# Attention in fp32: row sums of the first two key tiles from one strip of ones, after an addition on VectorE

**Profile.** How to read it: one execution, slowest core, us unless ns; L and a number is a source line. 1 busy time by engine, 2 the same in 40 slices (tenths; PEclk the granted TensorE clock), 3 DMA queues, 4 the chain that set the end, 5 groups by cost and what they waited for, 6 DMA issues and landing times. The chain is left out here.

```text
span 1933.8 us, 27243 instructions
## 1 busy us (share of the span) xinstructions
PE 1798.7 (93%) x10349; PEld 1347.6 (70%) x10349; DVE 1164.6 (60%) x2041; ACT 752.9 (39%) x1425; POOL 371.0 (19%) x289
## 2 busy tenths in 40 slices
PE   3899999999999999999994899999999999999997
PEld 2555555555555555655773898998898988998995
DVE  3767666676767676587774644655384646566531
ACT  2254444444444444443331433432253423443320
POOL 1133322323233233223001011111111101111001
PEclk9899999999999999999995899999999999999999
DMA  6454544354545443444544552433252423433200
GB/s 212 132 137 132 148 117 133 107 144 121 158 121 143 117 130 84 129 129 133 170 150 115 176 182 79 138 108 126 66 160 77 138 75 113 126 117 126 89 22 33
DMA packets 127994, 237.43 MB, mean 123 GB/s; under 512 B 16712, under 2 KB 21448, under 8 KB 127825
## 3 DMA queue, kind: packets, MB, share of 16 engines
q1 hardware_dynamic: 120144, 214.36, 37.0%
q0 software_dynamic: 7712, 21.09, 3.5%
HBM read 176.35 MB, written 71.63 MB: 128 GB/s over the span
## 5 line engine op out<-in xcount | busy, mean ns | idle before, releaser
L780 DVE TENSOR_REDUCE top<-score_bank 128x1 f32<-128x512 f32 x512 | 347.5, 687 | 274.8 <-PE score_bank L554 274.4
L682 ACT ACTIVATE prob<-turn_bank 128x512 f32<-128x512 f32 x512 | 301.1, 597 | 401.7 <-PE turn_bank L565 401.0
L424 POOL TENSOR_SCALAR prob<-prob 128x2048 f32<-128x2048 f32 x128 | 244.2, 1908 | 589.0 <-ACT prob L682 589.0
L1300 ACT ACTIVATE gel<-up_bank,b1s 128x384 f32<-128x384 f32 x256 | 148.9, 582 | 437.4 <-PE up_bank L1167 437.3
L554 PE MATMUL score_bank<-ks,qs 96*128 96x512 f32 x512 | 232.8, 456 | 35.1 <-DVE top L780 20.7
L1399 DVE CAST hh<-gel 128x768 fp32r<-128x768 f32 x128 | 72.2, 564 | 261.7 <-ACT gel L1300 260.1
L554 PEld LDWEIGHTS score_bank<-ks,qs 96*128 96x128 f32 x512 | 98.6, 193 | 171.9 <-issue 103.9
L565 PE MATMUL turn_bank<-qs,ks 97*128 97x512 f32 x512 | 206.8, 404 | 1.5 <-DMA qs<-shift_dram 1.5
L1167 PE MATMUL up_bank<-gTh,w1l 128*128 128x256 f32 (+1 forms) x1024 | 181.6, 299 | 12.7 <-issue 12.5
L1167 PE MATMUL up_bank<-gTl,w1h 128*128 128x256 f32 (+1 forms) x1024 | 180.5, 298 | 0.0
L1167 PE MATMUL up_bank<-gTh,w1h 128*128 128x256 f32 (+1 forms) x1024 | 180.5, 298 | 0.0
(11 more groups left out here) (238 smaller groups left out, 2419.1 us busy)
## 6 DMA issues: line engine op xcount, KB each, us to landing
w1s<-in_L_ffn_w SPq DMA_DIRECT2D x32, 1024.0 KB, 5.0
w2s<-in_L_ffn_w SPq DMA_DIRECT2D x32, 1024.0 KB, 5.2
qs<-parts_q SPq DMA_DIRECT2D x96, 256.0 KB, 4.0
ks<-parts_k SPq DMA_DIRECT2D x96, 256.0 KB, 4.8
xn<-in_x SPq DMA_DIRECT2D x8, 1024.0 KB, 6.3
parts_q<-qh SPq DMA_DIRECT2D x32, 256.0 KB, 2.1
parts_q<-ql SPq DMA_DIRECT2D x32, 256.0 KB, 2.2
parts_k<-kh SPq DMA_DIRECT2D x32, 256.0 KB, 2.8
```

Of the source, the lines that this page charges most:

```text
L424: pool.tensor_scalar(prob[n % QUADS][:], prob[n % QUADS][:], 1.0, EXP_FLOOR, ALU.min, ALU.max).then_inc(clipped, 1)
L682: act.activation(prob[n % QUADS][:, j, :], turn_bank[u % 2][:], ACT.Exp).then_inc(exp_done, 1)
L780: dve.tensor_reduce(top[g % 2][:, n:n + 1], score_bank[s % 2][:], AX_X, ALU.max).then_inc(top_done, 1)
L1300: act.activation(gel[f % 2][:, half * HALF:(half + 1) * HALF], up_bank[n % 2][:, 0:HALF], ACT.Gelu, bias=b1s[:, c * FT + f:c * FT + f + 1] ...
```

**Starting point.**

- time, median of 3: 1936.61 us (1935.03 to 1937.86)
- profiled execution: 1935.74 us, its span 1933.8 us
- PE busy (TensorE): 1798.7 us, 93% of the span
- DVE busy (VectorE): 1164.6 us, 60%
- ACT busy (ScalarE): 752.9 us, 39%
- POOL busy (GpSimd): 371.0 us, 19%
- mean granted TensorE clock: 0.966 of full speed

**Reference program.**

```python
q = (query @ Wq + bq).reshape(B, Nq, H, D).transpose(0, 2, 1, 3)
k = (key_value @ Wk + bk).reshape(B, Nkv, H, D).transpose(0, 2, 1, 3)
v = (key_value @ Wv + bv).reshape(B, Nkv, H, D).transpose(0, 2, 1, 3)
attn = jnp.einsum('bhqd,bhkd->bhqk', q, k) * scale
attn = jnp.clip(attn, -CLAMP, CLAMP)
attn = jax.nn.softmax(attn, axis=-1)
attn = jnp.where(jnp.any(jnp.isnan(attn)), jnp.asarray(1.0 / Nkv, attn.dtype), attn)
x = jnp.einsum('bhqk,bhkd->bqhd', attn, v).reshape(B, Nq, Cq)
return x @ Wo + bo
```

**Modification.** The probabilities of key tiles 0 and 1 of a group are added on VectorE, in place in the buffer of tile 0, in four operations of 128x512, one at steps with remainder 15 modulo 16, two at remainder 0 and one at remainder 1. TensorE leaves out the ones pass of tile 0, and that of tile 1 reads the sum. The buffer of tile 0 comes free only after that pass. Normalisation is divided over two steps, and transposes of the context, pieces of two projections, and the statistics of the layer normalisation move by one to five steps.

```diff
--- before.py
+++ after.py
@@ -107,14 +107,16 @@
     FLOOR = -CLAMP + 64.0
     UP = 2.0 ** -10
     EXP_FLOOR = math.exp(-64.0)
+    PAIRS = (0,)
+    SUMS = T - len(PAIRS)
     HALVES = ((0, 0), (0, 2), (1, 0), (1, 2))
     assert T == 4 and HG == 4 and CT == 4 and CKT == 3
 
     PLAN = [((0, 1, 3), "q", 1, 0), ((4, 5, 7), "k", 1, 0), ((11, 13), "v", 1, 0)]
     PLAN += [((16, 17, 19), "q", 2, 0), ((20, 21, 23), "k", 2, 0), ((24, 25, 27), "q", 3, 0), ((28, 29, 31), "k", 3, 0)]
     PLAN += [((32, 33), "v", 2, 0), ((35, 36), "v", 3, 0)]
-    PLAN += [((s,), "x", c, 1) for c, s in enumerate((37, 39, 40, 41))] + [((s,), "c", c, 1) for c, s in enumerate((43, 44, 45))]
-    PLAN += [((47, 48, 49), "q", 0, 1), ((51, 52, 53), "k", 0, 1), ((60, 61), "v", 0, 1)]
+    PLAN += [((s,), "x", c, 1) for c, s in enumerate((37, 39, 40, 41))] + [((s,), "c", c, 1) for c, s in enumerate((44, 45, 47))]
+    PLAN += [((48, 49, 51), "q", 0, 1), ((52, 53, 55), "k", 0, 1), ((60, 61), "v", 0, 1)]
     HEAD = [("x", c) for c in range(CT)] + [("c", c) for c in range(CKT)] + [("q", 0), ("k", 0), ("v", 0)]
     BASE = (B - 1) * BT
     ROUTE = [BASE + r for r in (86, 102, 114)] + [BASE + 16 * b + 78 for b in range(3, B)]
@@ -152,6 +154,16 @@
 
     def lows(i):
         return sum(1 for f in FILLS[:i + 1] if f[1] in BY_DVE + BY_BOTH)
+
+    def in_pair(n):
+        return n % T // 2 in PAIRS
+
+    def sums_by(n):
+        k = n % T
+        return n // T * SUMS + k + 1 - sum(1 for p in PAIRS if 2 * p + 1 <= k)
+
+    def added_by(n):
+        return HG * (n // T * len(PAIRS) + sum(1 for p in PAIRS if 2 * p + 1 <= n % T))
 
     def uses(g, slots):
         return g // slots + 1
@@ -263,6 +275,8 @@
         exp_done = sem("exp_done")
         clipped = sem("clipped")
         weighed = sem("weighed")
+        added = sem("added")
+        summed = sem("summed")
         norm = sem("norm")
         att_done = sem("att_done")
         att_out = [sem(f"att_out{i}") for i in range(2)]
@@ -396,7 +410,7 @@
                     write_parts(i)
                 for i in read_at.get(s, []):
                     stack(i)
-                u = s - TURN - WEIGH - NORM - 1
+                u = s - TURN - WEIGH - NORM - 2
                 if 0 <= u < TILES and u % GT == GT - 1:
                     g = u // GT
                     sp.wait_ge(att_done, g + 1)
@@ -440,7 +454,7 @@
             pool.wait_ge(keep["made"], MADE)
             deviation(0)
             for s in range(LAST):
-                if s % BT == 16 and s // BT + 1 < B:
+                if s % BT == 20 and s // BT + 1 < B:
                     deviation(s // BT + 1)
                 u = s - TURN
                 if 0 <= u < TILES and u % HG == HG - 1:
@@ -576,12 +590,18 @@
                         pe.wait_ge(att_done, g)
                 for j in range(HG):
                     h = g % CT * HG + j
-                    pe.matmul(att_bank[j * D:(j + 1) * D, :], v[:, k, h * D:(h + 1) * D], prob[n % QUADS][:, j, :],
-                              start=(k == 0), stop=(k == T - 1))
-                for j in range(HG):
-                    last = pe.matmul(sum_bank[j * D:(j + 1) * D, :], ones[:, 0:D], prob[n % QUADS][:, j, :],
+                    last = pe.matmul(att_bank[j * D:(j + 1) * D, :], v[:, k, h * D:(h + 1) * D], prob[n % QUADS][:, j, :],
                                      start=(k == 0), stop=(k == T - 1))
                 last.then_inc(weighed, 1)
+                if in_pair(n) and k % 2 == 0:
+                    return
+                source, first = prob[n % QUADS], k == 0
+                if in_pair(n):
+                    pe.wait_ge(added, added_by(n))
+                    source, first = prob[(n - 1) % QUADS], k == 1
+                for j in range(HG):
+                    last = pe.matmul(sum_bank[j * D:(j + 1) * D, :], ones[:, 0:D], source[:, j, :], start=first, stop=(k == T - 1))
+                last.then_inc(summed, 1)
 
             pe.wait_ge(keep["made"], MADE)
             for s in range(-1, LAST):
@@ -677,7 +697,7 @@
                     if j == 0 and n < QUADS:
                         act.wait_ge(w_low, 2 + n)
                     if j == 0 and n >= QUADS:
-                        act.wait_ge(weighed, n - QUADS + 1)
+                        act.wait_ge(summed, sums_by(n - QUADS + 1 if in_pair(n - QUADS) and n % 2 == QUADS % 2 else n - QUADS))
                     act.wait_ge(turn_full, u + 1)
                     act.activation(prob[n % QUADS][:, j, :], turn_bank[u % 2][:], ACT.Exp).then_inc(exp_done, 1)
                 for i in at_step.get(s, []):
@@ -779,11 +799,20 @@
                 dve.wait_ge(score_full, s + 1)
                 dve.tensor_reduce(top[g % 2][:, n:n + 1], score_bank[s % 2][:], AX_X, ALU.max).then_inc(top_done, 1)
 
-            def normalise(g):
-                dve.wait_ge(weighed, (g + 1) * T)
+            def add_pair(n, j):
+                if j == 0:
+                    dve.wait_ge(clipped, n + 2)
+                    dve.wait_ge(weighed, n + 1)
+                whole = prob[n % QUADS]
+                dve.tensor_tensor(whole[:, j, :], whole[:, j, :], prob[(n + 1) % QUADS][:, j, :], ALU.add).then_inc(added, 1)
+
+            def turn_sums(g):
+                dve.wait_ge(summed, (g + 1) * SUMS)
                 dve.transpose(sumT[:], sum_bank[:]).then_inc(norm, 1)
                 dve.wait_ge(norm, 3 * g + 1)
                 dve.reciprocal(rinv[:], sumT[:].rearrange("p (q d) -> p q d", d=D)[:, :, 0]).then_inc(norm, 1)
+
+            def normalise(g):
                 dve.wait_ge(norm, 3 * g + 2)
                 dve.transpose(rinvT[:], rinv[:].unsqueeze(2).to_broadcast([P, S // D, D])).then_inc(norm, 1)
                 dve.wait_ge(norm, 3 * g + 3)
@@ -857,7 +886,13 @@
                     row_max(s)
                 u = s - TURN - WEIGH - NORM
                 if 0 <= u < TILES and u % GT == GT - 1:
-                    normalise(u // GT)
+                    turn_sums(u // GT)
+                if 0 < u <= TILES and u % GT == 0:
+                    normalise(u // GT - 1)
+                n = (s - TURN - WEIGH - HG) // HG
+                if 0 <= n < TILES // HG and n % 2 == 0 and in_pair(n) and s - 4 * n - TURN - WEIGH - HG in (0, 1, 2):
+                    for j in ((0,), (1, 2), (3,))[s - 4 * n - TURN - WEIGH - HG]:
+                        add_pair(n, j)
                 for i in at_step.get(s if s < 0 else s - 1, []) if s else []:
                     if FILLS[i][1:] == ("q", 0, 0):
                         weights_low(2)
@@ -873,9 +908,9 @@
                             dve.tensor_reduce(nan_row[:], nan_acc[:], AX_X, ALU.add).then_inc(nan_s, 1)
                 b, q = s // BT + 1, s % BT
                 if 0 <= s and b < B:
-                    if q in range(9, 9 + T):
-                        layernorm_stats(b, q - 9)
-                    if q == 14:
+                    if q in range(14, 14 + T):
+                        layernorm_stats(b, q - 14)
+                    if q == 18:
                         layernorm_sums(b)
                     if q == 28:
                         layernorm_deviation(b)
```

**After the run.** The kernel now needs 2.0% more time.

| | before | after |
|---|---|---|
| time, median of 4 each | 1937.23 us | 1976.04 us (1973.08 to 1981.25) |
| ratio, 95% interval | | 1.0205 (1.0177 to 1.0232), slower, clear of the noise |
| span of the profiled execution | 1933.8 us | 1971.2 us |
| first to last turned score matmul | 76.5 to 914.5, 838.0 us | 78.9 to 948.4, 869.5 us |
| first to last `up` matmul of the experts | 815.5 us | 818.0 us |

So 31.5 of the span's 37.4 us lie in attention, in the stretch that the turned score matmuls cover. Each stretch is read from one profiled execution, and executions of one kernel lie some us apart (1973.08 to 1981.25 us for the changed one), so differences of stretches are good to a few us.

The account below looks back on a forecast made before the run. TensorE was taken to bound the kernel up to about 920 us, VectorE next. The saving of 34.7 us, less 10, less 6, plus 2, made about 21 us faster: 1915 us, range 1904 to 1932.

Parts of the forecast that it names:

- A quarter of the ones passes: TensorE in attention: one of four ones passes per group goes, 34.7 us, nearly all on the path at 95% busy.
- The additions at 0.6 us each: VectorE in attention: 4 additions for each of 32 groups, 77 us, busy share from 67 to about 76%.
- most groups hide the additions: Between a group's two weighings: only one group in four, at the layer normalisation, loses 1 to 1.5 us, in 7.
- Splitting the normalisation: Normalisation divided over two steps: returns 2 us or so.
- The late release of the probability buffer: ScalarE's exponential held until the joint sum is done: 6 us lost, together with scattered waits of score matmuls.
- The strongest way to the other side: Row maxima queue behind additions in every group: 42 us lost against 34.7, kernel 1944 us; chance of slower 0.09.

**Why the prediction was wrong.**

The forecast was 1915 us, 21 us faster; the kernel took 1976.04 us, 39 us slower. The main cause is the 128 additions on VectorE: with the additions alone taken out, and the sum of the two tiles left incomplete, the stretch of attention from the first to the last turned score matmul took 822.7 us and not 869.5, 46.8 us less. The stretch comes out of three parts ("the moves" are the edits of the change that only place other work elsewhere, and the divided normalisation), 838.0 - 25.4 + 10.1 + 46.8 = 869.5 us: the moves gain 25.4, dropping the ones pass with its late buffer loses 10.1, and the additions lose 46.8. The forecast had a gain of 2, a gain of 28.7 (34.7 less 6) and a loss of 10 in their places. The sizes are of single executions, and the 10.1 us may be off by as much as its own size; a gain of 28.7 us is out of reach.

- **"A quarter of the ones passes, 34.7 us, leaves TensorE, nearly all of it on the path."** The busy time did leave, but the path did not shorten. This is the step that failed first. TensorE's 95% was read as if nothing else ran to the same deadline. The key projection of the next group passes through ScalarE, VectorE, a write to memory (591.72 to 595.72 us in one place) and a stacking copy (issued at 595.78, landed at 600.90, used at 600.99), and that chain of over 9 us does not run on TensorE's time. Before, its keys landed 2.5 and 1.2 us ahead of use in two of four groups. With the moves alone they land 0.45 us ahead, and with the pass gone as well 0.09 us, at every such start: of the 64 steps of a sequence (four groups of 16) step 14 became 0.86 us shorter and step 15 0.72 us longer. The landings show this wait in the traces; shortening the chain was not tried. In group 1 the pass was saved at step 30, and the step stayed at 3.33 us: a small VectorE operation held up by a clip sets its length (2.42 us with the clip shortened). What was left of the saving went with the clock: 41 us of attention ran at the lower level with the pass gone, 7 us with it kept. The two sequences without such a stretch gained 0.3 and 2.2 us of the 4.3 a sequence that were forecast.
- **The additions at 0.6 us each, 77 us in all.** VectorE's busy share came out as forecast, 74% where 76% was expected, but the additions were mis-sized, 0.83 us in the mean, and for a reason. The durations came from operations with one input in PSUM or one input alone. The additions have both inputs in SBUF, and one that begins while GpSimd's clip (1.9 us) is running ends half a microsecond after the clip and takes 1.2 to 2.3 us; 15 of the 128 did. With the clip cut to an eighth of the columns no addition took over 0.78 us and the kernel took 1944.55 us. The same cut in a kernel with the moves and no additions gave 8.8 us of the stretch, against 29.9 with the additions, so about 21 us of the 46.8 are this meeting of additions and clip. The trace of before held the hint: a VectorE product of 128x4 elements took 1.15 us at 601.40 us, beside a clip, and its followers, as small, 0.16 to 0.17 us. The Trainium skill, page "SBUF — State Buffer", section "Who interferes with whom", says that a VectorE instruction with two SBUF inputs contends with a GpSimd instruction that reads SBUF, and that the one issued first holds the shared pair until it ends. By that rule, the trace agrees: 605.71 us for the clip's end, 606.24 for the addition's.
- **"TensorE has 7 to 8 us there and VectorE 5, so most groups hide the additions."** The order of work within the steps was not looked at, and no group hid the additions: the four groups of a sequence lost 0.6, 1.2, 1.5 and 3.6 us to them, where 1 to 1.5 us in one of four was forecast. VectorE works in order. At step 48 two additions stand ahead of the low part of the last context transpose, which the change had moved to just there; TensorE waits 3.27 us, and the matmuls after it run at the lower clock (0.63 us for 0.40). Steps 48 and 49 took 8.08 us against 4.70 without additions, 3.4 us a sequence, 23.6 us in all, since the last sequence has no next one to transpose for. Steps 2, 18 and 34, where the joint sum waits, are 3.0 us a sequence longer, 21.8 us in all. Together these are 45.4 of the 46.8 us. Shortening the clip took 2.5 us a sequence from steps 2, 18 and 34 and nothing from steps 48 and 49 (8.04 us), so the meeting with the clip and the order at step 48 are two costs of about the same size. With the low parts put ahead of the additions step 48 was 1.4 us shorter and step 34 as much longer.
- **"Splitting the normalisation returns 2 us or so."** Mis-sized the other way, and the moves of the context transposes were given nothing at all. The moves alone took the kernel to 1914.76 us, 21 us faster than before: TensorE's granted clock is 1.00 and not 0.97 between 300 and 700 us, step 13 is 1.2 us shorter in each of six sequences, which is the split's part, and steps 45 to 47 are 3.9 us shorter, of which step 48 takes back 1.6. That this is close to the forecast is chance.
- **The late release of the probability buffer, 6 us with scattered waits.** ScalarE did wait for the joint sum, 109.9 us between 100 and 900 us, but turned score matmuls waited for ScalarE 3.9 us in the same stretch, against 2.3 before. It was not isolated from the missing ones pass, so its share of the 10.1 us stays open.
- **The strongest way to the other side**, row maxima queueing behind additions in every group, had the right place and was given 1944 us. What it lacked was the clip, and the low parts of other work that queue behind additions too.

**What to carry to other kernels.**

Work taken off a busy engine shortens the kernel only until the next chain with a latency of its own, here projection, write, stacking copy, meets it; so look up how far ahead of use each transfer lands before counting a saving. Cost work added to an in-order engine by what it stands ahead of at that very step, not by the idle share of the stretch, and by what the neighbouring engine is running, for elementwise work from SBUF to SBUF above all. When a change is several edits, price each: here the side moves were worth 21 us by themselves, and the main idea cost more than they brought.

**What the runs showed of the hardware.**

- An elementwise VectorE operation of 128x512 on SBUF inputs that starts during a GpSimd operation does not slow down in proportion but ends about 0.5 us after the other's end: 1.2 to 2.3 us for a 0.68 us addition, in 15 of 18 cases; the other three came right behind an addition already under way, and there the GpSimd operation took 2.5 us and not 1.9. A scale-and-subtract with one SBUF input tensor and an SBUF result, 0.54 us by itself, took 2.14 us in one such place, and a 128x4 product 1.15 us for 0.16. Row maxima of a PSUM bank, operations on a PSUM bank and an SBUF tensor, and the statistics of the layer normalisation, which read SBUF alone, took 0.68 us beside a clip as without one.
- TensorE waited 3.27 us ahead of step 48's projection, and the matmuls behind it ran at the lower of its two clocks (1.2 GHz against 2.4, 0.63 us for 0.40). In attention the kernel with the moves alone had 7 us at that level, the kernel before 44 us and the changed one 61 us. Less work for TensorE came with a lower clock: 1.00 with all four ones passes, 0.97 with one less and no additions, between 500 and 700 us.
